# Three small moves in the instruction order of a cross-attention and MLP kernel

**Profile.** The page is one execution under the profiler, slowest core; times in us unless marked ns, Lnnn a source line. Parts: engine busy times, 40 slices in busy tenths (PEclk is TensorE's granted clock), DMA queues, the critical chain, the costliest instruction groups (busy, mean ns, idle before and its releaser), DMA issues.

```text
span 191.5 us, 4360 instructions
## 1 busy us (share of the span) xinstructions
PE 172.8 (90%) x1502; PEld 143.7 (75%) x1502; DVE 126.5 (66%) x380; ACT 124.0 (65%) x258; POOL 99.2 (52%) x83
## 2 busy tenths in 40 slices
PE   0489498799999999999999999999699999999994
PEld 0367387677977787788778877666598998998893
DVE  7997497567888777997689787478595532432111
ACT  4978848587777777786778666746698256336400
POOL 8200999468697679677976798310052112202200
PEclk9999789999999999999999999999999999999999
DMA  5999877785986558667775650000001011002103
GB/s 180 327 340 208 211 164 189 199 186 136 216 185 151 160 150 195 145 152 162 154 181 136 163 141 4 0 3 0 0 0 58 0 55 56 27 27 58 55 0 110
DMA packets 24497, 23.40 MB, mean 122 GB/s; under 512 B 2176, under 2 KB 22912, under 8 KB 24480
## 3 DMA queue, kind: packets, MB, share of 16 engines
q1 hardware_dynamic: 24432, 23.05, 47.9%
q0 software_dynamic: 48, 0.13, 0.3%
HBM read 4.30 MB, written 2.10 MB: 33 GB/s over the span
## 4 chain that ended last, share of the span: by engine, by line
PE 81%; ACT 6%; DVE 5%; DMA 4%; issue 2%; DVEq 0%; SPq 0%; ACTq 0%
PE bank L1016 75%; DMA qm<-qhl 2%; PE bank L1079 2%; DMA cs<-in_ctx 2%; PE bank L1242 2%; PE bank L1053 2%; DVE mc L850 1%; ACT pt L704 1%; DVE stats L803 1%; ACT xn L539 1%; ACT L695 1%; ACT pt L632 1%; PE bank L1029 1%; DVE cn L814 1%; ACT qs L684 1%
## 5 line engine op out<-in xcount | busy, mean ns | idle before, releaser
L392 POOL TENSOR_TENSOR km<-ks,consts 32x1024 fp32r<-32x1024 f32 x16 | 30.4, 1904 | 28.5 <-PE bank L1016 19.0
L850 DVE TENSOR_REDUCE mc<-bank 128x8 f32<-128x512 f32 x64 | 40.7, 681 | 5.2 <-PE bank L1016 5.0
L632 ACT ACTIVATE pt<-bank 128x512 f32<-128x512 f32 x64 | 36.5, 596 | 7.2 <-PE bank L1016 6.9
L1016 PE MATMUL bank<-qs,kbd 128*128 128x256 f32 x128 | 34.7, 299 | 0.4 <-ACT pt L632 0.3
L704 ACT ACTIVATE pt<-bank,b 128x512 f32<-128x512 f32 x32 | 21.6, 688 | 20.3 <-PE bank L1016 20.1
L486 POOL TENSOR_TENSOR cs<-x,row 128x512 f32<-128x512 f32 x8 | 10.3, 1296 | 45.7 <-DVE cn L965 31.6
L1016 PE MATMUL bank<-qm,rsel 128*128 128x256 f32 x128 | 32.2, 280 | 0.0
L400 POOL TENSOR_TENSOR kbd<-ks,consts 128x1024 fp32r<-128x1024 f32 x16 | 30.5, 1907 | 0.7 <-PE bank L1016 0.7
L1016 PE MATMUL bank<-w,pt 128*128 128x128 f32 x256 | 29.7, 275 | 0.0
L1016 PEld LDWEIGHTS bank<-w,pt 128*128 128x128 f32 x256 | 29.2, 192 | 0.1
L1016 PE MATMUL bank<-km,qm 128*128 128x256 f32 x128 | 26.3, 316 | 3.1 <-DMA qm<-qhl 1.9
(11 more groups left out here) (108 smaller groups left out, 271.0 us busy)
## 6 DMA issues: line engine op xcount, KB each, us to landing
qs<-qhl SPq DMA_DIRECT2D x64, 128.0 KB, 3.1
qm<-maskt SPq DMA_DIRECT2D x16, 256.0 KB, 3.8
ks<-khl SPq DMA_DIRECT2D x16, 128.0 KB, 3.1
qm<-qhl SPq DMA_DIRECT2D x16, 128.0 KB, 3.0
out<-cn SPq DMA_DIRECT2D x7, 256.0 KB, 2.2
xs<-in_x SPq DMA_DIRECT2D x2, 512.0 KB, 6.5
xs<-in_x SPq DMA_DIRECT2D x4, 256.0 KB, 7.3
w<-in_weights SPq DMA_DIRECT2D x3, 256.0 KB, 3.6
```

Source lines behind the costliest of these rows:

```text
L392: nc.gpsimd.tensor_tensor(km[par][0:R, :, :, :], ks[0:R, :, ds(M * b, M)].bitcast(F32).unsqueeze(2).to_broadcast([R, G, HG, M]), hsel[0:R, ...
L632: nc.scalar.activation(pt[par][:, 2 * k:2 * k + 2, :], t_bank[k % 2][:, :].rearrange("p (j n) -> p j n", j=2), ACT.Exp, scale=SCALE).then_ ...
L850: nc.vector.tensor_reduce(mc[par][:, t, RX + 8 * half:RX + 8 * half + 8], s_bank[k][:, :].rearrange("p (h m) -> p h m", m=M), AX.X, ALU.ma ...
L1016: return nc.tensor.matmul(o, lhsT, rhs, start=start, stop=stop, **kw)
```

**Old kernel.**

| | before |
|---|---|
| median of 3 runs | 194.21 us (193.25 to 195.21) |
| profiled execution: its time | 193.29 us |
| profiled execution: its span | 191.5 us |
| TensorE matmuls busy | 172.8 us (90%) |
| VectorE busy | 126.5 us (66%) |
| ScalarE busy | 124.0 us (65%) |
| GpSimd busy | 99.2 us (52%) |
| share of TensorE in the chain of waits | 81% |
| granted TensorE clock, share of full speed | 0.991 |

**Task.**

```python
B, N, M, C = 16, 256, 64, 128; H = 16; D = C // H
xq  = layer_norm(x, qn_w, qn_b)
ctx = layer_norm(context, cn_w, cn_b)
q = (xq @ q_w).reshape(B, N, H, D)
kv = (ctx @ kv_w).reshape(B, M, 2, H, D)
k, v = (kv[:, :, 0], kv[:, :, 1])
attn = jnp.einsum('bnhd,bmhd->bhnm', q, k) * scale
attn = jnp.where(xa_mask[:, None, :, :], neg, attn)
attn = jax.nn.softmax(attn, axis=-1)
out = jnp.einsum('bhnm,bmhd->bnhd', attn, v).reshape(B, N, C)
x = x + out @ proj_w + proj_b
h = layer_norm(x, n2_w, n2_b)
h = jax.nn.gelu(h @ fc1_w + fc1_b, approximate=False) @ fc2_w + fc2_b
return x + h
```

**Change tried.** It has three parts. GpSimd's `prepare` makes the bounds keys of batch `b + 1` first, and waits for them only until the bounds scores of batch `b - 1`, the last reader of that buffer, are done; the wait for `t_mm` (the scores of batch `b - 2`) now stands behind them, ahead of `k_slots`. In a group, TensorE's `project_q` moves from ahead of the third part of the bounds scores to behind it. In the MLP, the transposes of the next chunk move from behind fc1's fourth part to behind its second, and ScalarE's `h_high` of the next chunk from behind the fourth Gelu to behind the second.

```diff
--- before.py
+++ after.py
@@ -405,9 +405,10 @@
 
             def prepare(b, par):
 
+                if b + 1 < B:
+                    pool.wait_ge(s_mm, 4 * b)
+                    k_for_max(b + 1, 1 - par)
                 pool.wait_ge(t_mm, 4 * (b - 1))
-                if not isinstance(b, int) or b + 1 < B:
-                    k_for_max(b + 1, 1 - par)
                 k_slots(b, par)
 
             def prepare_v(b, par):
@@ -703,7 +704,7 @@
                         act.wait_ge(f1_mm, KH * j + k + 1)
                         nc.scalar.activation(gl[par][:, k, :], s_bank[k][:, :], ACT.Gelu, bias=b1[:, k:k + 1])\
                             .then_inc(gelu_done, 1)
-                    if k == KH - 1 and hasc(j + 1):
+                    if k == 1 and hasc(j + 1):
                         h_high(j + 1, 1 - par)
                 if isinstance(j, int) and j == 1:
 
@@ -1207,14 +1208,14 @@
                         scores_for_max(i + 2, k, ahead)
                 if has(i):
                     scores(i, 2, turn)
-                if has(i + 3):
-
-                    pe.wait_ge(mct_done, i + 2)
-                    project_q(i + 3)
                 if isinstance(i, int) and i == 1:
                     values(3)
                 if has(i + 2):
                     scores_for_max(i + 2, 2, ahead)
+                if has(i + 3):
+
+                    pe.wait_ge(mct_done, i + 2)
+                    project_q(i + 3)
                 if has(i):
                     scores(i, 3, turn)
                 if has(i + 2):
@@ -1284,8 +1285,8 @@
                 for k in range(KH):
                     if hasc(j):
                         fc1(j, k, par)
-                if hasc(j + 1):
-                    h_transposed(j + 1, 1 - par)
+                    if k == 1 and hasc(j + 1):
+                        h_transposed(j + 1, 1 - par)
                 if hasc(j - 1):
                     fc2(j - 1, 1 - par)
 
```

**Outcome.** Faster: a run takes 1.5% less time than it did.

| | before | after |
|---|---|---|
| median of 20 runs | 193.83 us (191.97 to 196.01) | 191.63 us (188.72 to 193.53) |
| profiled execution: its time | 193.29 us | 191.9 us |
| profiled execution: its span | 191.5 us | 190.1 us |

The ratio of after to before is 0.9847, with a 95% interval of 0.9808 to 0.9887: about 3.0 us faster (2.2 to 3.7). It compares only the fast executions of the two kernels with each other, and so is not the quotient of the two medians.

What follows compares the result with a forecast made beforehand. The prediction took TensorE, busy 90% of the span, to bound the kernel where the change acts. Gains of 2.6 us (groups) and 1.2 us (MLP) took 194.2 us to 190.4 us, range 188.9 to 192.4.

Steps and rivals of the forecast that it cites:

- The gap in each group: Ahead of TensorE's query projection: two matmuls fill 0.24 of 0.27 us lost, over eleven full groups (2 to 12) 2.6 us.
- The MLP: Chunk 1's fc1: h_high behind two Gelus instead of four starts it 1.2 us sooner; nothing won in the other chunks.
- GpSimd's keys: Bounds keys, waiting 28.5 us in all: starting them about 1.3 us earlier is worth nothing, as TensorE isn't waiting for them.
- The sum: Whole kernel: 2.6 us from the groups plus 1.2 us from the MLP, 3.8 us faster.
- The strongest way to the other side: New wait cancels the groups' gain; six transposes inside fc1 stall TensorE 0.70 us each: 197.2 us; slower by over 1%: 0.04.
- the slack of the query copies: In the groups: query copies leave at the same moment, the next group starts 0.24 us sooner; their slack should bear it.

**Why the prediction was right in its two gains and too large in its sum.**

The forecast was 190.4 us (188.9 to 192.4), 3.8 us less than before; the median measured was 191.63 us.

The main cause of the measured outcome (ratio 0.9847, about 3.0 us faster) is the order of TensorE's stream. The gap ahead of the query projection closed in every full group: the ten periods from group 2 to group 12 take 62.44 us instead of 64.65, and with the projection moved alone 62.42 us. The second, smaller cause is that fc1 of the MLP's second chunk no longer waits for four Gelus. A loss of 0.9 us in group 1 takes a part of it back.

- **The gap in each group, forecast at 0.24 us x 11 groups = 2.6 us: right.** Ten periods gave 2.21 us, by the trace. The eleventh lies in the stretch behind group 12, which became 0.27 us shorter with the projection moved alone. Together that is 2.5 us. The reason given was right too: the projection starts 0.12 us after the end of ScalarE's copy of the transposed x in both kernels, and the two matmuls of the bounds scores fill the time until then. The Trainium skill, in "TensorE: Matmul & The Clock Gate", section "Step-by-step: what each phase is for", says that TensorE pulls weight loads ahead but keeps the matmuls in program order. The traces agree: later matmuls that were ready didn't pass the waiting projection, and only moving them in the source filled the 0.39 us between the loads, where 0.12 us is usual.
- **The MLP, forecast at 1.2 us once, because `h_high` of the second chunk then stands behind two Gelus and not four, and at nothing per chunk: right.** With the MLP part alone the stretch to fc1 of the second chunk was 1.18 us shorter (28.96 instead of 30.14 us), and a chunk took 6.81 us as before.
- **GpSimd's keys, forecast at nothing: right.** With only GpSimd's order changed the kernel took 0.9992 of the time before (0.9947 to 1.0037), though the bounds keys' wait fell from 28.5 to 11.2 us. Most of it moved to the score keys, whose wait rose from 0.7 to 16.2 us, and ten periods still took 64.65 us.
- **The sum, forecast at 3.8 us: the failed step.** It added up groups 2 to 12 and the MLP, and without a reason counted group 1 as unchanged, though the diff moves its projection too. In group 1 eight weight loads for the values of the last four batches stand on the same spot, so the projection was delayed not by 0.24 us into an idle gap but by 1.14 us. ScalarE does `q_high`, an exponential and the copy of those values in this order, so the copy ended late, and TensorE waited 1.01 us for it ahead of the numerator, which goes into the bank that held those values. Group 1 went from 6.21 to 7.13 us, and with only this projection put back it took 6.21 us again. The Trainium skill, in "TensorE: Matmul & The Clock Gate", section "Architectural detail: the array is 16× 32×32, not 1× 128×128", calls ScalarE's queue strictly first in, first out. The trace agrees: ScalarE sat idle for 3.54 us at `q_high`, and the copy of the values behind it came only after it.
- **The price by the traces.** 2.21 us in the ten periods, 1.41 us from group 12 to fc1 of the second chunk, and 0.92 us lost in group 1 make 2.7 us, within the 2.2 to 3.7 us of the measured ratio. The whole change timed once more gave 0.9858 (0.9799 to 0.9918), that is 2.7 us.
- **The strongest way to the other side, a new wait in the shorter groups as long as the gap, and transposes that stall TensorE inside fc1, didn't come.** In the whole change a chunk took 6.80 us. But the slack of the query copies is thin: the shorter group leaves a transfer 3.9 us instead of 4.1. In one period, of all those in five profiles with the projection moved, the transfer took 4.2 us and TensorE waited 0.48 us for it. In the profile after, two of the ten periods took 6.29 and 6.31 us instead of 6.23, with 0.17 us of idle time ahead of the numerator's loads. VectorE's quotient of the batch before, whose end the numerator waits for, ended only 0.11 and 0.12 us ahead of them.

What stays open is how the single steps show in the device time. The 0.9 us of group 1 don't: the kernel with that projection put back was timed at 0.9846 (0.9782 to 0.9911) beside 0.9858, which can't separate them. Nor does the gain of the projection by itself: with it alone moved the ratio was 0.9981 (0.9926 to 1.0036), at most 1.4 us faster, where its trace gives 1.6 us behind the first 36 us. The main cause rests on the traces, and on the whole change being faster by a margin clear of noise.

**What to carry to other kernels.**

When the bounding engine waits briefly for a small copy in each turn of a pipeline, put independent work of about the length of the gap ahead of the waiting instruction; the gain is at most the gap, times the turns (here 0.22 of the 0.27 us in each). Then go through the turns that differ (the first, the last, those with one-time work on the same spot) one by one, because there the same move can delay another engine's in-order list and cost several gaps (here 0.92 us). And see how much slack the transfers have that must land within a turn, since a shorter turn takes from it. A long wait on an engine off the critical path, as GpSimd's 28.5 us, is no gain in itself: ask who waits for what it makes.

**What the runs showed of the hardware.**

Up to group 1's bounds scores TensorE and what it waits for run the same code in all eight profiles, and this stretch took from 35.83 to 37.83 us, while the stretches behind it repeat within about 0.1 us, save the one with the late transfer. The two profiles of the whole change differ by 1.41 us in it (37.83 and 36.42 us) and by 1.3 us in their spans. It explains a part of the spread of the device times, which is 4.0 us before and 4.8 us after.

At its end TensorE waits for the first use of batch 3's queries, for 0.32 us in one profile and 2.41 us in another, after GpSimd had finished the keys in question (at 33.03 us in the latter). What it waits for is the transfer of the queries into `qm`. Issued between 32.50 and 33.12 us, this transfer of 128 KB landed after 3.2 to 4.7 us, and in each of the eight profiles TensorE's load started within about 0.1 us of the landing. In the full groups behind it the same kind of transfer mostly took 3.0 us, with single ones up to 4.2 us.

For effects below 1 us in such a kernel the cut trace tells more than the device time: it gave group 1's loss as 0.90 to 0.92 us in each comparison, while the intervals of the times were 0.8 to 2.7% wide.

The Trainium skill, "Perfetto Trace Analysis", section "Optimization Strategy", says that a gap that keeps repeating on the engine that should be saturated can mean too few buffers for the next tile. Here the repeated gap was another case: a wait for a copy just under way, closed by order alone, with no buffer added (0.22 us in each period).
